# VectorE takes a finished unit's output ahead of the step's subtraction of the maxima

### Which function is being tuned?

```python
q = (x @ Wq).reshape(h, n, d); k = ...; v = ...          # n = 2048, d = 256, h = 8
a = jnp.einsum('hnd,hmd->hnm', q, k) * scale
a = a + spatial_encoding + edge_encoding                 # both are adj
mask = spatial_encoding == 0.0
a = jnp.where(mask, -1000000.0, a)
a = jax.nn.softmax(a, axis=-1)
a = jnp.where(mask, 0.0, a)
out = jnp.einsum('hnm,hmd->hnd', a, v)
...
return out @ Wout                                        # then x + this, and a layernorm
```

### What was edited?

In VectorE's loop over the steps, the call of `take_output` moves from behind `subtract_max` to ahead of it. No operation is added, dropped or altered.

```diff
             for step in range(STEPS):
                 h, s = divmod(step, HS)
                 u, j = divmod(step, C)
+                if j == LAG - C and u >= 2:
+                    take_output(u - 2)
                 if 0 <= step - BEHIND < PAIRS - TAIL:
                     subtract_max(step - BEHIND)
                 elif PAIRS - TAIL <= step - BEHIND + 1 < PAIRS:
                     subtract_max(step - BEHIND + 1)
-                if j == LAG - C and u >= 2:
-                    take_output(u - 2)
                 early = extras(step)[:1] if step < LAG else []
                 if step < PAIRS:
                     add_bias(step)
```

### Where does the old version spend its time?

How to read it: one execution, slowest core, us unless ns; L and a number is a source line. 1 busy time by engine, 2 the same in 40 slices (tenths; PEclk the granted TensorE clock), 3 DMA queues, 4 the chain that set the end, 5 groups by cost and what they waited for, 6 DMA issues and landing times.

```text
span 2210.8 us, 37846 instructions
## 1 busy us (share of the span) xinstructions
PE 2129.0 (96%) x14872; PEld 1971.3 (89%) x14872; DVE 1860.4 (84%) x2378; ACT 1011.3 (46%) x1413; POOL 649.0 (29%) x525
## 2 busy tenths in 40 slices
PE   7999968999999999999999999999999999999996
PEld 6999957888998999899989999999989998999886
DVE  7999968889878887888788878887888888887887
ACT  4788742334443444344434444444434443444334
POOL 0444447656321332133212421142214321331000
PEclk9999989999999999999999999999999999999998
DMA  3544256544322332233223322233223322332211
GB/s 117 186 153 157 71 173 218 165 145 160 107 95 97 110 115 91 91 106 122 94 95 99 127 92 96 96 120 104 92 96 116 109 92 95 110 110 91 85 59 39
DMA packets 90368, 248.55 MB, mean 112 GB/s; under 512 B 10208, under 2 KB 34400, under 8 KB 88032
## 3 DMA queue, kind: packets, MB, share of 16 engines
q1 hardware_dynamic: 67456, 176.45, 24.3%
q0 software_dynamic: 20288, 68.17, 9.3%
q10 hardware_dynamic: 2464, 1.71, 0.3%
HBM read 208.54 MB, written 37.75 MB: 111 GB/s over the span
## 4 chain that ended last, share of the span: by engine, by line
PE 75%; DVE 6%; issue 2%; ACT 1%; POOL 0%; DVEq 0%; ACTq 0%
PE l_acc L965 10%; PE l_acc L967 10%; PE l_acc L966 10%; PE l_score L897 10%; PE l_score L899 10%; PE l_score L898 10%; PE l_extra L897 5%; PE l_extra L899 5%; PE l_extra L898 5%; DVE l_pt_lo L1081 1%; DVE l_ring L1189 1%; DVE l_ring L1166 1%; DVE x L1215 1%; PE l_extra L914 1%; PE l_extra L910 1%
## 5 line engine op out<-in xcount | busy, mean ns | idle before, releaser
L965 PE MATMUL l_acc<-l_vp_hi,l_pt_hi 128*128 128x258 f32 x2048 | 587.2, 287 | 22.9 <-DVE x L1215 22.0
L842 POOL TENSOR_TENSOR l_w_lo<-w_raw,l_w_hi 128x512 fp32r<-128x512 f32 x182 | 302.5, 1662 | 1031.8 <-ACT l_w_hi L997 1030.4
L967 PE MATMUL l_acc<-l_vp_hi,l_pt_lo 128*128 128x258 f32 x2048 | 579.9, 283 | 0.0
L966 PE MATMUL l_acc<-l_vp_lo,l_pt_hi 128*128 128x256 f32 x2048 | 577.4, 282 | 0.0
L1017 ACT ACTIVATE l_ring<-l_ring 128x1024 f32<-128x1024 f32 x164 | 174.0, 1061 | 542.5 <-DVE l_ring L1189 542.4
L965 PEld LDWEIGHTS l_acc<-l_vp_hi,l_pt_hi 128*128 128x128 f32 x2048 | 389.4, 190 | 29.1 <-issue 26.1
L897 PE MATMUL l_score<-l_qt_hi,l_kt_hi 128*128 128x512 f32 x1024 | 406.7, 397 | 3.3 <-DVE l_ring L1166 2.2
L899 PE MATMUL l_score<-l_qt_hi,l_kt_lo 128*128 128x512 f32 x1024 | 403.7, 394 | 0.0
L898 PE MATMUL l_score<-l_qt_lo,l_kt_hi 128*128 128x512 f32 x1024 | 403.5, 394 | 0.0
L966 PEld LDWEIGHTS l_acc<-l_vp_lo,l_pt_hi 128*128 128x128 f32 x2048 | 391.4, 191 | 1.6
L967 PEld LDWEIGHTS l_acc<-l_vp_hi,l_pt_lo 128*128 128x128 f32 x2048 | 389.6, 190 | 0.0
(11 more groups left out here) (186 smaller groups left out, 4220.4 us busy)
## 6 DMA issues: line engine op xcount, KB each, us to landing
l_bias_t<-bias_scratch SPq DMA_DIRECT2D x224, 512.0 KB, 3.2
l_adj_n<-in_adj_dram SPq DMA_DIRECT2D x8, 2048.0 KB, 8.1
at_scratch<-l_raw SPq DMA_DIRECT2D x64, 256.0 KB, 2.2
l_bias_t<-at_scratch SPq DMA_DIRECT2D x32, 512.0 KB, 4.0
bias_scratch<-l_bias_t POOLq DMA_DIRECT2D x32, 512.0 KB, 4.0
w_raw<-in_L_gnn_Wv_dram POOLq DMA_DIRECT2D x64, 256.0 KB, 3.2
w_raw<-in_L_gnn_Wq_dram POOLq DMA_DIRECT2D x62, 256.0 KB, 3.2
w_raw<-in_L_gnn_Wk_dram POOLq DMA_DIRECT2D x56, 256.0 KB, 3.2
```

The costliest lines, as they stand in the source:

```text
L842: nc.gpsimd.tensor_tensor(lo, w_raw_tile(w), hi.bitcast(f32), ALU.subtract).then_inc(w_lo_pool, 1)
L965: nc.tensor.matmul(acc[:, t, 0:VW], pt_hi[p % 2][:, rc, rows], v_hi, start=first, stop=False)
L966: nc.tensor.matmul(acc[:, t, 0:D], pt_hi[p % 2][:, rc, rows], v_lo, start=False, stop=False)
L967: last = nc.tensor.matmul(acc[:, t, 0:VW], pt_lo[p % 2][:, rc, rows], v_hi, start=False, stop=end)
```

### What were the times without the change?

| what | value |
|---|---|
| time, median of 3 runs (lowest to highest) | 2213.86 us (2213.49 to 2215.0) |
| the profiled execution's own time; its span | 2212.89 us; 2210.8 us |
| busy: TensorE matmuls (PE), VectorE (DVE), ScalarE (ACT), GpSimd (POOL) | 96%, 84%, 46%, 29% of the span |
| chain that ended last: PE, DVE, ACT | 75%, 6%, 1% of the span |
| mean granted TensorE clock | 0.99 |
| PE's waits for `take_output`, by length | 6.03 us at 2175; 3.59 at 445; 2.12 at 504; eight of 1.28 to 1.29 at 687, 919, 1150, 1382, 1614, 1846, 2077 and 2128 |

### What happened to the run time?

Run time went down by 0.5%.

| | before | after |
|---|---|---|
| time, median (lowest to highest) | 2213.68 us (2213.49 to 2215.0, 4 runs) | 2202.84 us (2202.8 to 2203.63, 4 runs) |
| ratio of the times, 95% interval | | 0.995 [0.9938, 0.9962] |
| the profiled execution's own time; its span | 2212.89; 2210.8 us | 2202.80; 2201.0 us |
| mean granted TensorE clock | 0.99 | 0.99 |

The account below looks back on a forecast made before the run. The prediction took TensorE as the bound, busy 96% of the span, with VectorE gating it in places. Gains of 9.0 us at eight waits, half of 1.13 us twice, and 0.3 us sum to 10.5: 2203.4 us, range 2198.5 to 2209.5.

Parts of the forecast that it names:

- The path: At a query unit's fourth step, VectorE subtracts before emptying a complete accumulation; TensorE idles 1.29 us, of which 0.16 would remain.
- The size: Eight waits of TensorE, 1.28 to 1.29 us each, shortened by one VectorE subtraction of 1.13 us: 9.0 us gained.
- Nothing given back at these outputs: Subtraction ends about 2 us later, but exponential and rounded copy end about 1153.0, before the low part starts at 1153.08.
- The first head: Two longer TensorE waits there, 3.59 and 2.12 us, can give 1.13 us each, of which half was counted.
- The end: The 6.03 us wait of TensorE near the end of the kernel, counted as a gain of 0.3 us.
- The strongest way to the other side: VectorE arrives early, stands still, ScalarE's exponential comes late: 0.7 us at some 21 other units, about 2219 us; slower: 0.04.

### Why was the prediction right?

The change made the kernel 10.8 us faster (2213.68 to 2202.84 us), and the main cause is that the accumulator is released one VectorE operation earlier at eight outputs where TensorE stood waiting for it. With the new order at those eight outputs alone the kernel took 2204.22 us, with the new order at the 23 others alone 2212.14, against 2214.41 for the kernel before on the same chip. With an operation of the subtraction's size put ahead of the eight outputs of the changed kernel, the eight waits were back at 1.29 us and the time at 2212.32 us; with the same operation put a few operations later it was 2203.17 us.

- *The path.* The forecast was that at these outputs VectorE comes late to an accumulation that is already complete, does a subtraction that nobody waits for yet, and lets TensorE idle meanwhile. That held: the eight waits went from 1.28 to 1.29 us each to 0.15 to 0.16 us. The Trainium skill's page "Perfetto Trace Analysis" (section "Optimization Strategies") says to work on the engine that keeps the matmul engine idle; the trace agrees in a narrow form, since here that engine got no less work, only another order.
- *The size.* It was put at 8 x 1.13 = 9.0 us, from the distance between successive starts on VectorE. Between the first and the last of the eight the lead of the changed kernel's trace grew by 1.12 us an output, and the additional operation cost 9.2 us for eight.
- *Nothing given back at these outputs.* The subtraction, the exponential and the rounded copy were forecast to be ready just before the low part needs them. The copy ended at 1150.92 us, the low part began at 1151.05, with no idle time marked.
- *The first head* was mis-sized. Its two waits, 3.59 and 2.12 us, were counted at half of 1.13 us each, 1.13 us together, and the head gave nothing. Both waits did shrink, by 1.14 and 1.13 us, and the stretches behind them in which TensorE ran at the lower of its two clocks (granted 0.50) became shorter or went, so that TensorE was 4.54 us ahead in the scores that followed (504.89 us, against 509.43 before). It lost all of that before the next head's first long wait: there it was 0.21 us behind, as it had been by 0.20 before the first step that the change touches. It had two new waits of 1.07 and 1.96 us, 3.03 together, for low parts of the keys from VectorE, and after the second ran at the lower clock for 2.4 us. VectorE is loaded with the masks of the first head there, and GpSimd adds them; some of its operations last twice as long or more, and the earlier release changed which. That the loss has this cause is read from the trace, and was not tried.
- *The end*, counted as 0.3 us, was mis-sized the other way. With the new order at the eight outputs alone the wait for the last release in the loop was 4.49 us, with it everywhere 3.36, so the whole subtraction was gained, 1.13 us. That the two errors nearly cancel is luck: 9.0 + 0 + 1.1 = 10.1 us, where 10.5 was forecast. The profiled spans differ by 9.8 us, since the changed kernel's execution was 0.2 us behind to begin with. The medians differ by 10.8; the runs of the kernel before lie 1.5 us apart.
- *The strongest way to the other side* was that VectorE arrives before an accumulation is complete, stands still with the subtraction undone, and delays TensorE by 0.7 us at each of some 21 outputs. Its first half happened: 14 such waits, 12.2 us, the longest 0.9. Its second did not: with the new order at the 23 other outputs alone these 14 waits are all there, and TensorE starts at 687.44 and 2128.44 us the products that it started at 687.42 and 2128.39 before. VectorE's waits for scores did not shrink in exchange (249.6 us in all with that order, 248.8 before); its busy time did, by 9.5 us. That the 14 waits took the place of stalls inside its operations fits these sums, but was not tried.

### What carries over to other kernels?

An engine that executes in order should first do what another engine is waiting for, and then what only its own later work needs. What the swap is worth can be read before it is made: find the waits whose releaser is the last operation of the group, check that the data was complete when the engine arrived, and count the smaller of the wait and the operation that stood in between, once for each wait. Count it in full only where TensorE sets the pace afterwards. In the one stretch here where TensorE soon waited for the releasing engine again, the first head, the gain was lost whole.

### What did the runs show of the hardware that was not expected?

VectorE's busy time fell by 9.9 us with no operation dropped, and that was nearly the size of the gain without being its cause: with the new order at the eight outputs alone it was 1860.6 us and the kernel 10.2 us faster, with the order at the others alone it was 1850.9 us and the kernel 2.3 us faster. Busy time on VectorE holds stalls. In the first head of the changed kernel a subtraction, 1.21 to 1.23 us long in 187 of its 256 rows, lasted 2.89, while GpSimd worked on the low part of a weight tile (timeline of DVE and of POOL):

```profile
515.96 2.89 DVE L1189 TENSOR_TENSOR xt<-xt,l_shift 128x1024 f32<-128x1024 f32 x1
```

```profile
516.46 1.30 POOL L842 TENSOR_TENSOR l_w_lo<-w_raw,l_w_hi 128x512 fp32r<-128x512 f32 x1
```

GpSimd's operation ends at 517.76 and VectorE's at 518.85, 1.09 us later: about its own length, as if it had begun when the other was done. The Trainium skill's page "SBUF — State Buffer" (section "Summary: rules for kernel authors") says that a VectorE operation with two SBUF inputs and a GpSimd operation that reads SBUF block each other, the second one to issue waiting until the first is finished. This pair agrees with it in that one operation seems to have stood still until the other was done. It does not show that the second one waited: by the profile VectorE's row starts 0.50 us ahead of GpSimd's, though starts and ends on GpSimd are rough there. No run here changed the pair alone.

TensorE's granted clock fell after some of its waits. Before the change it was 0.50, the lower of its two levels (1.2 GHz), from 506.0 to 508.8 us, soon after the wait of 2.12 us in the first head; after the change that wait was 0.99 us, and the clock 1.00 (2.4 GHz) from 501.5 to 505.0. The same product in the timeline of PE, before and then after:

```profile
507.97 0.42 PE L965 MATMUL l_acc<-l_vp_hi,l_pt_hi 128*128 128x258 f32 x1
```

```profile
503.99 0.28 PE L965 MATMUL l_acc<-l_vp_hi,l_pt_hi 128*128 128x258 f32 x1
```

So a wait there cost more than its own length. At the eight outputs it did not: before the change the clock was 1.00 for over 9 us behind each of those waits, and the gain, 1.12 us an output, has no part from the clock.

The runs of the kernels that kept the eight long waits lie further apart (2213.36 to 2215.72, 2211.22 to 2213.57 and 2211.16 to 2213.07 us) than those of the kernels without them (2202.8 to 2203.63, 2204.06 to 2204.65 and 2202.72 to 2203.67 us, in fewer runs). Why was not looked into.
